# Attention block with windowed softmax and a gated expert layer: the row of maxima is laid out by cut, sent in four transfers, and the attention engines' work is reordered

## What was changed

The cut maxima lie as (cut, parity, head) and no longer as (parity, cut, head). So `write_mrow` sends one row at a time, four transfers of eight rows' worth each, where two carried sixteen, and the semaphore counts double. On TensorE, `transpose_m` moves from the end of a half step to the start of the next (the same place in the order, but for the first ones); `turn_sums` moves behind the projections; the second `scores_a` of a half step moves from before `probs_v` to behind the second `scores_b`; and the `keep_busy(4)` matmuls of sequences 4 to 7 are gone. On VectorE and GpSimd the pieces of a step are put in another order.

```diff
--- before.py
+++ after.py
@@ -283,10 +283,10 @@
             def write_mrow(b, hf):
                 sp.wait_ge(mt_ready, after(mt_ready, 2 * b + hf + 1))
                 for par in range(2):
-                    r, at = 64 * par + ROWS, 16 * par
-                    sp.dma_start(qst[b % DEEP][hf][r:r + 2, :, 32 * hf:32 * hf + S],
-                                 mt[hf][at:at + 16, :]
-                                 ).then_inc(mrow_ready[hf], 16)
+                    for part in range(2):
+                        r, at = 64 * par + ROWS + part, 16 * part + 8 * par
+                        sp.dma_start(qst[b % DEEP][hf][r:r + 1, :, 32 * hf:32 * hf + S], mt[hf][at:at + 8, :]
+                                     ).then_inc(mrow_ready[hf], 16)
 
             x_v = x.rearrange("p (t d) -> p t d", t=NT)
             sp.dma_start(xs[:, 0:2], x_v[:, 0:2]).then_inc(x_first, 16)
@@ -307,7 +307,6 @@
             read_stacks(1)
             write_mrow(0, 0)
             write_parts(2)
-            write_mrow(0, 1)
             def load_late():
                 for dst, src in ((w1s, w1.rearrange("p (c d) -> p c d", c=FF)),
                                  (w2s, w2.rearrange("p (c d) -> p c d", c=FF)),
@@ -319,14 +318,13 @@
                     sp.dma_start(dst[:], src).then_inc(late_loaded, 16)
 
             def step(b):
+                write_mrow(b, 1)
                 if b + 2 < B:
                     read_stacks(b + 2)
                 if b + 1 < B:
                     write_mrow(b + 1, 0)
                 if b + 3 < B:
                     write_parts(b + 3)
-                if b + 1 < B:
-                    write_mrow(b + 1, 1)
                 if b == B - 2:
                     load_late()
 
@@ -398,7 +396,7 @@
 
                 eo, sel, n = pair // 2, pair % 2, b % DEEP
                 if sel == 0:
-                    pe.wait_ge(mrow_ready[eo], after(mrow_ready[eo], 32 * (b + 1)))
+                    pe.wait_ge(mrow_ready[eo], after(mrow_ready[eo], 64 * (b + 1)))
                 pe.wait_ge(exp_done, after(exp_done, 4 * b + pair))
                 for h2 in range(H2):
                     for half, at in spans(eo, sel):
@@ -416,7 +414,7 @@
                 pe.wait_ge(norm_step, after(norm_step, 3 * (2 * b + hf - 2)))
                 for sel in range(2):
                     m = pe.transpose(pst[0:32, 64 * sel:64 * sel + 64].bitcast(BF16),
-                                     mp[:, sel].rearrange("p a c h -> p (a c h)"), idb[:])
+                                     mp[:, sel].rearrange("p c a h -> p (c a h)"), idb[:])
                 m.then_inc(mt_done, 1)
 
             def probs_v(b, pair):
@@ -521,28 +519,30 @@
             transpose_x(2)
             scores_a(0, 2)
             project_qk(2)
+            transpose_m(0, 0)
             scores_a(0, 3)
-            transpose_m(0, 0)
             keep_busy(8)
             pe.wait_ge(qk_ready, after(qk_ready, 12))
             transpose_x(3)
-            pe.wait_ge(mt_ready, after(mt_ready, 1))
-            transpose_m(0, 1)
 
             def half_step(b, eo):
 
                 ahead, prep, later = b + 1 < B, b + 3 < B, b + 4 < B
+                if eo == 0:
+                    transpose_m(b, 1)
+                elif ahead:
+                    transpose_m(b + 1, 0)
                 scores_b(b, 2 * eo)
                 if ahead:
                     scores_a(b + 1, 2 * eo)
-                if b or eo:
-                    turn_sums(b - 1 + eo, 1 - eo)
                 if eo == 0:
                     if prep:
                         pe.wait_ge(att_ready, after(att_ready, b - 1))
                         project_qk(b + 3)
                     if not ahead:
                         turn_tokens(0)
+                    if b:
+                        turn_sums(b - 1, 1)
                 else:
                     if ahead:
                         if prep:
@@ -553,12 +553,11 @@
                         project_out(b - 1)
                     if not ahead:
                         turn_tokens(1)
-                if not later and (b or eo):
-                    keep_busy(4)
+                    turn_sums(b, 0)
+                probs_v(b, 2 * eo)
+                scores_b(b, 2 * eo + 1)
                 if ahead:
                     scores_a(b + 1, 2 * eo + 1)
-                probs_v(b, 2 * eo)
-                scores_b(b, 2 * eo + 1)
                 if eo == 0:
                     if b:
                         if prep:
@@ -570,8 +569,6 @@
                 elif not ahead:
                     turn_tokens(2)
                 probs_v(b, 2 * eo + 1)
-                if ahead:
-                    transpose_m(b + 1, eo)
 
             for b in range(B):
                 for eo in range(2):
@@ -898,7 +895,7 @@
                 pool.wait_ge(max_done, after(max_done, 4 * b + 2 * hf + 2))
                 pool.wait_ge(mt_done, after(mt_done, 2 * b + hf))
                 src = nm[:, 4 * hf:4 * hf + 4, :].rearrange("p (a s) h -> p s a h", a=2)
-                high, low = mp[:, :, :, 0], mp[:, :, :, 1]
+                high, low = mp[:, :, 0], mp[:, :, 1]
                 pool.tensor_copy(high, src).then_inc(mp_step, 1)
                 pool.wait_ge(mp_step, after(mp_step, 4 * b + 2 * hf + 1))
                 pool.tensor_tensor(low, src, high, ALU.subtract).then_inc(mp_step, 1)
@@ -934,16 +931,17 @@
                 group = group_normed(b)
                 if b + 2 < B:
                     copy_x1v(b + 2)
-                if b + 1 < B:
-                    cut_m(b + 1, 0)
                 if b + 4 < B:
                     second_root_x(b + 4)
                 if group is not None:
                     root_tokens(group)
                 if b + 1 < B:
+                    cut_m(b + 1, 0)
+                if b + 5 < B:
+                    first_root_x(b + 5)
+                if b + 1 < B:
                     cut_m(b + 1, 1)
                 if b + 5 < B:
-                    first_root_x(b + 5)
                     norm_x(b + 5)
 
             for b in range(B):
@@ -1059,7 +1057,7 @@
 
             def copy_mt(b, hf):
                 dve.wait_ge(mt_done, after(mt_done, 2 * b + hf + 1))
-                dve.wait_ge(mrow_ready[hf], after(mrow_ready[hf], 32 * b))
+                dve.wait_ge(mrow_ready[hf], after(mrow_ready[hf], 64 * b))
                 dve.tensor_copy(mt[hf][:], pst[0:32, 0:128].bitcast(BF16)).then_inc(mt_ready, 1)
 
             def normalise(b, eo):
@@ -1164,48 +1162,45 @@
             maxima(0, 1)
             ln_c(3)
             maxima(0, 2)
+            copy_mt(0, 0)
             ln_d(3)
             maxima(0, 3)
-            copy_mt(0, 0)
             ln_a(4)
             cut_qk(2, 0)
-            copy_mt(0, 1)
             cut_qk(2, 1)
             ln_b(4)
 
             def step(b):
                 ahead, prep, group = b + 1 < B, b + 3 < B, group_normed(b)
+                copy_mt(b, 1)
                 if ahead:
                     maxima(b + 1, 0)
                 if b:
                     normalise(b - 1, 1)
+                if b + 4 < B:
+                    ln_c(b + 4)
                 if ahead:
                     maxima(b + 1, 1)
                 if b + 4 < B:
-                    ln_c(b + 4)
+                    ln_d(b + 4)
+                if group is not None:
+                    ln2_stats(group)
                 if prep:
                     cut_qk(b + 3, 0)
-                if group is not None:
-                    ln2_stats(group)
                 if ahead:
                     copy_mt(b + 1, 0)
-                if b + 4 < B:
-                    ln_d(b + 4)
-                if ahead:
                     maxima(b + 1, 2)
                 normalise(b, 0)
+                if prep:
+                    cut_qk(b + 3, 1)
+                if b:
+                    attention_out(b - 1)
+                if group is not None:
+                    normed_tokens(group)
+                if b + 5 < B:
+                    ln_a(b + 5)
                 if ahead:
                     maxima(b + 1, 3)
-                if b + 5 < B:
-                    ln_a(b + 5)
-                if b:
-                    attention_out(b - 1)
-                if prep:
-                    cut_qk(b + 3, 1)
-                if group is not None:
-                    normed_tokens(group)
-                if ahead:
-                    copy_mt(b + 1, 1)
                 else:
                     gate(GA)
                 if b + 5 < B:
```

## What the kernel has to compute

```python
h = _layernorm(x) * (1 + ca) + sa
# attention block on h: a second layernorm with gain and bias, 16 heads of 8, q/k/v projections
for i in range(0, S, w2):                       # S = 256, windows of 64, a new one each 32 tokens
    attn = softmax(einsum('bqd,bkd->bqk', qw * scale, kw))
    wo = einsum('bqk,bkd->bqd', attn, vw)
    ...                                         # overlapping windows blended by linear ramps
out = ctx @ wproj + bproj + residual
h = gelu(layernorm(out) @ w1 + b1) @ w2 + b2 + out
x = x + ga * h
h = _layernorm(x) * (1 + cb) + sb
# expert layer: 8 experts of 128 columns, weighted by a routing function of h
x = x + gb * sum_e weight_e * ((silu(h @ Wg_e) * (h @ Wu_e)) @ Wd_e)
```

## The kernel as it stood

| what | value |
|---|---|
| time, median of 3 runs | 299.7 us (294.63 to 302.33) |
| profiled execution, its own time | 296.96 us |
| span of its records | 295.1 us |
| mean granted TensorE clock | 0.897 of full speed |
| TensorE matmul busy | 236.7 us (80%) |
| TensorE weight load busy | 186.0 us (63%) |
| VectorE busy | 219.0 us (74%) |
| ScalarE busy | 138.2 us (47%) |
| GpSimd busy | 78.5 us (27%) |
| chain that ended last | PE 51%, DVE 18%, issue 11%, ACT 9%, DMA 4%, SPq 4% |

### Profiler output for the unedited kernel

One profiled execution on the slowest core, in us unless ns is written; L12 is line 12 of the kernel. 1 busy time (PEld: TensorE's weight loads), 2 busy tenths in 40 slices (PEclk: granted clock), 3 DMA queues, 4 the chain that ended last, 5 costly groups with the idle time before them and its releaser, 6 DMA issues.

```text
span 295.1 us, 10005 instructions
## 1 busy us (share of the span) xinstructions
PE 236.7 (80%) x4126; PEld 186.0 (63%) x4126; DVE 219.0 (74%) x602; ACT 138.2 (47%) x250; POOL 78.5 (27%) x116
## 2 busy tenths in 40 slices
PE   4675367879496979779879888798798999899991
PEld 3332245658375767667667656578586798688891
DVE  6565578787577785648863849887789986989795
ACT  2244515667455675536455574455632268124210
POOL 6253354352151430112111021654100350020300
PEclk9787557889779697979997999999999999999998
DMA  5303994768472485747005300000000001001011
GB/s 137 122 0 99 225 230 105 196 158 190 122 171 49 126 183 163 151 136 179 7 7 170 126 0 3 0 0 2 1 0 0 3 0 38 0 0 39 0 36 36
DMA packets 21451, 23.68 MB, mean 80 GB/s; under 512 B 2848, under 2 KB 18080, under 8 KB 21408
## 3 DMA queue, kind: packets, MB, share of 16 engines
q1 hardware_dynamic: 21408, 23.06, 30.4%
HBM read 14.67 MB, written 8.13 MB: 77 GB/s over the span
## 4 chain that ended last, share of the span: by engine, by line
PE 51%; DVE 18%; issue 11%; ACT 9%; DMA 4%; SPq 4%; POOL 2%; ACTq 0%; DVEq 0%; POOLq 0%
PE bank L635 7%; PE bank L433 6%; PE pair L391 4%; DVE xh L1012 4%; PE pair L407 4%; PE bank L443 4%; PE pair L617 4%; ACT prob L722 3%; PE pair L619 3%; PE pair L618 3%; PE bank L364 3%; PE bank L373 3%; DVE acc L1357 2%; DMA vmsk<-in_vmask 2%; PE bank L365 2%
## 5 line engine op out<-in xcount | busy, mean ns | idle before, releaser
L1057 DVE TENSOR_REDUCE nm<-pair 128x16 f32<-128x1024 f32 x32 | 39.2, 1224 | 19.4 <-PE pair L391 19.2
L722 ACT ACTIVATE prob<-pair 128x1024 f32<-128x1024 f32 x32 | 32.8, 1024 | 24.2 <-PE pair L407 23.7
L857 POOL TENSOR_TENSOR rs<-ve,mhalf 128x2 f32<-128x2 f32 (+1 forms) x24 | 21.8, 907 | 82.2 <-DVE ve L1009 75.7
L809 ACT ACTIVATE sg<-pair 128x512 f32<-128x512 f32 x32 | 18.8, 600 | 43.6 <-PE pair L619 42.0
L635 PEld LDWEIGHTS bank<-wds,hh 128*128 128x128 f32 x256 | 32.3, 191 | 7.0 <-issue 5.4
L635 PE MATMUL bank<-wds,hh 128*128 128x128 f32 x256 | 33.7, 277 | 2.8 <-DVE acc L1357 2.3
L433 PE MATMUL bank<-prob,vb 128*32 128x64 f32 x1024 | 23.9, 235 | 12.4 <-ACT prob L722 8.1
L1357 DVE SCALAR_TENSOR_TENSOR acc<-bank,rt,acc 128x128 f32<-128x128 f32 x112 | 32.9, 345 | 1.2
L617 PE MATMUL pair<-h3rest,wpart 128*128 128x512 f32 x64 | 27.6, 431 | 1.9 <-ACT sg L809 1.9
L433 PEld LDWEIGHTS bank<-prob,vb 128*32 128x32 f32 x1024 | 17.7, 117 | 17.3 <-ACT prob L722 11.1
L1259 DVE TENSOR_TENSOR hh<-sg,pair 128x512 f32<-128x512 f32 x32 | 21.9, 684 | 6.5 <-ACT sg L809 5.8
(11 more groups left out here) (151 smaller groups left out, 478.7 us busy)
## 6 DMA issues: line engine op xcount, KB each, us to landing
qst<-stack_scratch SPq DMA_DIRECT2D x32, 216.0 KB, 4.6
stack_scratch<-parts SPq DMA_DIRECT2D x16, 216.0 KB, 2.5
kst<-stack_scratch SPq DMA_DIRECT2D x16, 216.0 KB, 4.5
stack_scratch<-parts SPq DMA_DIRECT2D x16, 144.0 KB, 2.4
stack_scratch<-parts SPq DMA_DIRECT2D x16, 72.0 KB, 2.8
out_x<-fin SPq DMA_DIRECT2D x4, 256.0 KB, 2.3
xs<-in_x SPq DMA_DIRECT2D x1, 896.0 KB, 7.0
qst<-mt SPq DMA_DIRECT2D x32, 8.0 KB
```

The costliest lines, as they stand in the source:

```text
L722: act.activation(prob[:, :, :, pair % 2, :], psb[:].rearrange("p a (h q) -> p a h q", h=H2), ACT.Exp).then_inc(exp_done, 1)
L1057: dve.tensor_reduce(groups, psa[:].rearrange("p a (h k) -> p a h k", h=H2), AX_X, ALU.max, negate=True).then_inc(max_done, 1)
```

## Timing with the edit

Slower: a run takes 5.2% more time than it did.

The changed kernel takes 311.22 us (median of 10 runs, 306.17 to 315.12) against 297.26 us of the kernel before in the same runs. The ratio is 1.052, with a 95% interval of 1.041 to 1.063: slower. The forecast was 300.5 us, no change. Some executions of either kernel are a few per cent slower than its others, and the ratios and intervals here are taken without them, so they are not quite the quotients of the medians. The profiled execution took 311.5 us, with a span of 309.7 us against 295.1 us.

The account below looks back on a forecast made before the run. TensorE's program order was taken to set the attention stage's end (40 to 168 us); +2.4 - 4 - 3 - 2 + 6, about -0.6 us, and +1.5 us for the clock gave 300.5 us, no change, range 292 to 309.

Parts of the forecast that it names:

- The stall at the turn of the maxima, 6 us: Attention stage, TensorE: the moved scores make the maxima late, stalling 0.3 to 0.6 us in each of 14 half steps.
- the strongest way to the other side: Turn of the maxima: late VectorE stalls each half step over 1 us, doubled issues delay rows; 309 us; slower by over 2%: 0.28.
- Moving the sums' turn behind the projections, 2 us less: Attention stage, TensorE: the move fills perhaps 0.5 us of a wait in each of four steps, 2 us less.
- The extra issues, 2.4 us once at the start and hidden later: Issuing engine, start of attention: two more issues for each of two rows, 4 x 0.61 = 2.4 us; later ones hidden.
- The second scores as a filler of the exponential's wait, 3 us less: Attention half steps, TensorE: moved scores fill some 0.4 us of a 1.03 us wait in about seven half steps.
- The dummies' 4 us less: Attention stage, TensorE: eight groups of dummy matmuls, 0.44 to 0.85 us, most on the chain, go; about 4 us less.
- 1.5 us more for a lower clock: Sequences 4 to 7: without the dummy matmuls the granted clock may fall somewhat, counted as +1.5 us.

## Review

### Why the prediction was wrong

The main cause of the loss is the new order of work in the attention stage. It makes the cut maxima late (the two bf16 terms into which GpSimd cuts the row maxima), and TensorE, which keeps to its program, stands idle for them 18.0 us in 14 turns, where it waited nothing before. With the transfers put back to two and only the new order and the missing dummies left, the kernel still took 1.044 times the time before (1.033 to 1.054), and leaving out the dummies alone costs nothing; with the old order of the three engines back and the rest of the change left in, it took 1.029 (1.008 to 1.051). The split of the rows of maxima into four transfers is a second cause that would be enough by itself: alone on the kernel before it cost 1.044 (1.035 to 1.053). That the order is the larger of the two rests on 1.029 against 1.044 and on the waits in the trace; the intervals overlap.

Together they cost 1.052: in the changed kernel TensorE waited only 2.4 us for the rows. The new order on VectorE has a part in that. It cuts q and k sooner, so the large stores are out of the issuing engine's way: 12 of 16 rows were issued within 0.3 us of their copy by VectorE, 6 of 16 with four transfers alone in the old order. With the order on VectorE and GpSimd put back in the changed kernel the wait for the rows was 15.5 us.

The forecast, 300.5 us and no change, was a sum of five terms and an allowance for the clock (they come to 300.6).

- **The stall at the turn of the maxima, 6 us: the step that failed.** It said that the later scores leave 0.3 to 0.6 us of idle time in each of 14 half steps, reckoned from the 1.82 us between the reduction's start and the second cut's end. That counts TensorE's own move, as if VectorE and GpSimd were ready when the scores end; their new lists, which stood in the diff, had no term. For TensorE's move the size was right: 5.3 us of waits with the later scores alone in the kernel before, 6.1 us with VectorE's and GpSimd's old order in the changed kernel. With all of the new order the stall was 18.0 us, 1.3 us a time. By the timeline of the 14 turns about 5.6 us of it are VectorE's coming late to the reduction, in eight turns. In the turn at 117 us the scores ended at 113.92 and VectorE came at 115.17, since the new order puts the cut of q and k and the attention's output ahead of the last maxima. Some 4.7 us are two turns in which GpSimd waited for the square roots of a token group first, and some 3.0 us are five turns in which its cut itself ran slowly. The last 4.7 us are the path that TensorE had too little work to cover. The forecast had named a stall of over 1 us at every turn as the strongest way to the other side, at 309 us. Half of that came: VectorE was late, but the doubled issues, its other half, hardly delayed the rows.
- **Moving the sums' turn behind the projections, 2 us less: not gained, and by the waits wrong in sign.** TensorE's wait to be filled, for the copied product at the turn of the sums, was 0.6 us in all before. In the changed kernel VectorE waited 18.2 us for the sums where it had waited 5.2 us, with the last maxima queued behind them. With two transfers and the second scores back in their place, but the sums' turn still late, the kernel took 1.039 times the time before with 9.1 us of waits for the cut, and VectorE waited 14.4 us for the sums. With both of TensorE's moves undone and four transfers these were 1.3 and 7.4 us. What the move costs in time by itself was not measured. The run with four transfers, no dummies and all of the old order took 1.029, and 1.034 with the new order on VectorE and GpSimd alone; their intervals overlap, so that order shows little cost without TensorE's.
- **The extra issues, 2.4 us once at the start and hidden later: wrong for the old order, right for the new one.** Two issues take 1.27 us and four take 2.69 us, in one queue with six large stores that take 4 us. In the old order TensorE's waits for the rows went from 3.2 to 10.1 us. In the changed kernel they are hidden, as was said, and partly for the reason given, that the stores go out sooner; but TensorE stands idle meanwhile for the late cut.
- **The second scores as a filler of the exponential's wait, 3 us less: right in size.** The 1.03 us that the forecast read as one such wait is the exponential's own time, but the wait was there, 8.1 us in nine pieces, and fell to 5.4 us. Alone, though, the move made the kernel slower, 1.015 (1.006 to 1.024), by 5.3 us at the turn and more waits for the rows.
- **The dummies' 4 us less, and 1.5 us more for a lower clock: the first right in sign and near in size, the second not theirs.** Leaving them out of the kernel before gave 0.991 (0.981 to 1.000), about 2.7 us less, and the granted clock of the whole didn't fall (0.903 against 0.897). In the changed kernel it did in the stretch from 120 to 160 us, to 0.74 from 0.91, where TensorE was busy 28.6 us of 40 and not 32.4. Here are two stretches of 20 us in the kernel before, in the changed one, and in the changed one with two transfers (engines in the order PE, PEld, DVE, ACT, POOL, then the clock, the DMA share and GB/s):

```profile
120.00:140.00 20.00, 16.21 (x593) 13.62 (x593) 13.39 (x30) 10.01 (x17) 3.06 (x6) 0.91 0.63 150
140.00:160.00 20.00, 16.17 (x568) 13.25 (x569) 13.68 (x44) 10.23 (x16) 3.24 (x8) 0.91 0.13 42
```

```profile
120.00:140.00 20.00, 13.81 (x498) 11.58 (x488) 10.79 (x19) 9.05 (x15) 1.70 (x5) 0.74 0.55 130
140.00:160.00 20.00, 14.78 (x453) 12.37 (x452) 11.69 (x36) 8.34 (x13) 1.87 (x5) 0.74 0.27 59
```

```profile
120.00:140.00 20.00, 14.01 (x596) 11.37 (x597) 13.07 (x30) 10.69 (x18) 3.13 (x8) 1.00 0.61 160
140.00:160.00 20.00, 14.98 (x473) 12.86 (x461) 11.24 (x28) 8.30 (x12) 1.87 (x5) 0.76 0.16 30
```

The clock is not what makes the order's loss: a run of the changed kernel with two transfers took 304.48 us at a mean granted clock of 0.918, and runs of the kernel before beside it took 291.84 to 295.94 us at 0.912 to 0.916. Nor does the drop simply go with the stalls for the cut, which were 21.4 us there. The longest piece at the lower level (1.2 GHz) in the changed kernel, 129.5 to 139.7 us, begins inside the longest idle time of TensorE in that stretch, 4.32 us, and for that one the trace shows no releaser:

```profile
131.91 0.26 PE L405 MATMUL pair<-qst,kst 50*64 50x64 bf16 x3 [4.32 <-issue]
```

What share of the changed kernel's loss the drop makes was not measured. Nor was it settled what makes the idle time without a shown releaser, 10.8 us before, 12.2 us in the changed kernel and 17.6 us with TensorE's order put back.

### What to carry to other kernels

When a piece of work moves later on an in-order engine, walk its whole loop through the other engines' lists, not the shortest path by durations: the reduction starts when its engine comes to it, not when its input is there. The same holds for the third engine of the loop: GpSimd's list made 4.7 us of the wait here, VectorE's 5.6. Count the issues on a shared queue as a length of time, at the place where a small transfer stands behind large ones: splitting two transfers into four, 16 times, cost 4% here, and two tiny issues more without the split 2 to 3%. And two causes that sit in the same loop need not add: mending either one alone gave back only one to two parts in a hundred.

### What the runs showed of the hardware that was not expected

GpSimd's second cut takes 0.24 us, but 0.88 us four times in the changed kernel. In all four VectorE's subtraction of q and k, which reads two operands, starts 0.03 us after it; two of the lines:

```profile
90.09 0.88 POOL L901 TENSOR_TENSOR mp<-nm,mp 128x32 bf16<-128x32 f32 x1
90.12 0.75 DVE L1042 TENSOR_TENSOR qkr<-qk,parts 128x576 f32<-128x576 f32 x1
```

In the kernel before this cut stood beside other operations of VectorE and never took over 0.45 us. The first cut, a plain cast, took 0.67 us and not 0.21 once in each kernel, beside the same subtraction. The Trainium skill, in "SBUF — State Buffer", section "SBUF: two separate sides", says that VectorE and GpSimd share one pair of ports as an exclusive lock, that an operation of VectorE with two SBUF inputs takes it against a GpSimd one that reads SBUF, that whichever starts first gets it, and that the other blocks for the whole instruction. The trace agrees with it in the length: the 0.88 us are about the 0.75 us of the subtraction and a rest, and VectorE's 0.75 us are what the subtraction takes elsewhere. By the records GpSimd started first, by 0.03 us, and was the one that was held up; spans on GpSimd are rough, so which took the ports first stays open. In all four turns TensorE waited for the cut, which came 0.64 us later for it.

Issuing a transfer of one row (4 KB) took 0.635 us in the median, of two rows (8 KB) 0.613 us, and of a large store (72 to 216 KB) 0.49 us: the time goes by the transfer and not by its size.
